# Attention's large loads issued by GpSimd, and the expert layer's second product in 384-column matmuls

### Which function is being tuned?

```python
h = _L0_tok_ref(x, ...)                       # patches, ff, attention, ff
h = _layernorm(h + _L0_attn_ref(h, ...))      # 12 heads of 16, softmax
h = _layernorm(h + _L0_ffn_ref(h, ...))       # one of 3 experts per image
# inside the expert layer
h = gelu(einsum('bth,ehf->betf', x, W1) + b1) # 192 -> 768
y = einsum('betf,efh->beth', h, W2) + b2      # 768 -> 192
out = einsum('beth,be->bth', y, w)            # weight of the chosen expert
```

### Which lines change?

In both attention stages the loads of x (from the third tile on) and of the residual are begun by GpSimd, in its second slot (the residual in the third slot of the first attention), and no longer by SyncE between its placements; x has a second semaphore for them. In the expert stage the two products of one chunk with the high part of the hidden values become one matmul of 384 columns (high and low weights side by side), whose two halves land in two halves of one accumulator; the low part's product is added to the first half. There are four accumulators instead of two, and two banks for the hidden products instead of three. VectorE adds the bias to the second half first, and then the first half to that, in two operations where one was.

```diff
-                def load_x(t, u):
-                    sp.wait_ge(s_v, 2 * (t - 1))
-                    sp.dma_start(x[:, u].bitcast(F32), state_in[:, :, bass.ds(t * TILE, TILE)]).then_inc(s_x[u], 16)
-                def load_res(t, u):
-                    need(sp, s_pj, (t - 1) * (4 if normed else 2))
-                    sp.dma_start(res[:, u].bitcast(F32), state_res[:, :, bass.ds(t * TILE, TILE)]).then_inc(s_res[u], 16)
...
+                    place_first(t + 1, 1 - u)
+                    place_rest(t + 1, 1 - u)
...
+                def loads_res(t, j):
+                    return j == (1 if normed else 2)
...
                     if value_before(t, j):
                         await_values(pool, *value_before(t, j))
+                    if j == 1 and not (isinstance(t, int) and t >= NT - 2):
+                        pool.wait_ge(s_v, 2 * (t + 1))
+                        pool.dma_start(x[:, u].bitcast(F32), state_in[:, :, bass.ds((t + 2) * TILE, TILE)]).then_inc(s_xp[u], 16)
                     if not (isinstance(t, int) and t >= NT):
                         pool.wait_ge(s_eh, n + 1)
                         need(pool, s_t, n - 1)
+                        if loads_res(t, j):
+                            need(pool, s_pj, (t - 1) * (4 if normed else 2))
                         nc.gpsimd.tensor_tensor(el[:, j % 2], ee[:, j % 2], eh[:, j % 2], ALU.subtract).then_inc(s_el, 1)
+                        if loads_res(t, j):
+                            pool.dma_start(res[:, u].bitcast(F32), state_res[:, :, bass.ds(t * TILE, TILE)]).then_inc(s_res[u], 16)
...
-    HB, AB, RING = 3, 3, 2 * NC
+    HB, RING = 2, 2 * NC
...
-        acc = [m.ps(f"acc{i}", [P, TILE]) for i in range(2)]
+        acc = [m.ps(f"acc{i}", [P, TILE]) for i in range(BLK)]
...
-                        nc.vector.tensor_tensor(ya[:], acc[j % 2][:, 0:D], w2[:, u, 2 * NC * D:].bitcast(F32), ALU.add).then_inc(s_ya, 1)
+                        nc.vector.tensor_tensor(yc[:], acc[j][:, D:2 * D], w2[:, u, 2 * NC * D:].bitcast(F32), ALU.add).then_inc(s_yc, 1)
+                        dve.wait_ge(s_yc, c)
+                        nc.vector.tensor_tensor(ya[:], acc[j][:, 0:D], yc[:], ALU.add).then_inc(s_ya, 1)
...
-                        need(pe, s_ya, BLK * b + max(j - 1, 0))
-                        o = acc[j % 2][:, 0:D]
+                        need(pe, s_ya, BLK * b + j + 1)
+                        o = acc[j][:, 0:2 * D].rearrange("p (k d) -> p k d", k=2)
...
-                            a, c = w2[:, u, D * f:D * f + D], w2[:, u, D * (NC + f):D * (NC + f) + D]
-                            nc.tensor.matmul(o, h, a, start=f == 0, stop=False)
-                            nc.tensor.matmul(o, h, c, start=False, stop=False)
-                            last = nc.tensor.matmul(o, l, a, start=False, stop=f == NC - 1)
+                            both = w2[:, u, 0:2 * NC * D].rearrange("p (k f d) -> p k f d", k=2, f=NC)[:, :, f]
+                            nc.tensor.matmul(o, h, both, start=f == 0, stop=False, skip_group_check=True)
+                            last = nc.tensor.matmul(o[:, 0], l, both[:, 0], start=False, stop=f == NC - 1, skip_group_check=True)
```

More of the change, by code:

```diff
@@ L654, in att_stage @@
         s_x, s_res = m.sems("x_loaded", 2), m.sems("res_loaded", 2)
+        s_xp = m.sems("x_loaded_by_pool", 2)
         s_one, s_pl, s_pre = m.sem("one"), m.sems("kq_placed", 3), m.sem("preloaded")
@@ L805, in place_rest @@
                         place_q(sp, u, 2, 2, TOK, s_pl[2])
-                def load_x(t, u):
-                    sp.wait_ge(s_v, 2 * (t - 1))
-                    sp.dma_start(x[:, u].bitcast(F32), state_in[:, :, bass.ds(t * TILE, TILE)]).then_inc(s_x[u], 16)
-                def load_res(t, u):
-                    need(sp, s_pj, (t - 1) * (4 if normed else 2))
-                    sp.dma_start(res[:, u].bitcast(F32), state_res[:, :, bass.ds(t * TILE, TILE)]).then_inc(s_res[u], 16)
-                def body(t, u):
[L818 to L824, removed]
+                def body(t, u):
+                    place_first(t + 1, 1 - u)
+                    place_rest(t + 1, 1 - u)
                 place_first(0, 0)
@@ L833, in _ @@
                 body(6, 0)
-                body(7, 1)
                 if preload:
@@ L1115, in project @@
                     xs = (x[:, u, 0], x[:, u, 1], x[:, u, 2])
-                    if j == 0:
-                        need(pe, s_x[u], 8 * (t - u) + 16)
+                    if j == 0 and isinstance(t, int) and t < 2:
+                        pe.wait_ge(s_x[u], 16)
+                    elif j == 0:
+                        pe.wait_ge(s_xp[u], 8 * (t - u))
                     first = isinstance(t, int) and t == 0
@@ L1377, in moe_stage @@
         ya = m.sb("ya", [P, D], F32)
+        yc = m.sb("yc", [P, D], F32)
         yb = m.sb("yb", [P, BLK, D], F32)
@@ L1393, in moe_stage @@
         s_hid, s_g, s_gh, s_gl, s_acc = (m.sem(n) for n in ("hidden", "gelu", "gelu_hi", "gelu_lo", "summed"))
+        s_yc = m.sem("corrected")
         s_wc, s_ya, s_yb, s_bs, s_ag, s_ve, s_rt, s_o = (m.sem(n) for n in
@@ L1452, in load2 @@
                     e = entry(sp, 2 * SLOTS + b, NE - 1)
-                    need(sp, s_ya, BLK * (b - 1))
+                    need(sp, s_ya, BLK * b if not (isinstance(b, int) and b < 2) else 0)
                     sp.dma_start(w2[:, u].bitcast(F32), second[:, bass.ds(e * W2C, W2C)]).then_inc(s_w2[u], 16)
@@ L1552, in finish @@
                         dve.wait_ge(s_acc, c)
-                        nc.vector.tensor_tensor(ya[:], acc[j % 2][:, 0:D], w2[:, u, 2 * NC * D:].bitcast(F32), ALU.add).then_inc(s_ya, 1)
-                        dve.wait_ge(s_ya, c)
+                        nc.vector.tensor_tensor(yc[:], acc[j][:, D:2 * D], w2[:, u, 2 * NC * D:].bitcast(F32), ALU.add).then_inc(s_yc, 1)
+                        dve.wait_ge(s_yc, c)
+                        nc.vector.tensor_tensor(ya[:], acc[j][:, 0:D], yc[:], ALU.add).then_inc(s_ya, 1)
+                        dve.wait_ge(s_ya, c + BLK)
                         nc.vector.scalar_tensor_tensor(out=yb[:, j], in0=ya[:], scalar=wc[:, j:j + 1], in1=xt[:, r, j, 0:D],
@@ L1586, in _ @@
                 nc.vector.memset(mark[:], 0.0).then_inc(s_o, BLK)
+                nc.vector.memset(mv[:, 0, 0:1], 0.0).then_inc(s_ya, BLK)
                 ready(0, 0)
```

### What did one profiled run look like?

How to read it: one execution, slowest core, us unless ns; L and a number is a source line. 1 busy time by engine, 2 the same in 40 slices (tenths; PEclk the granted TensorE clock), 3 DMA queues, 4 the chain that set the end, 5 groups by cost and what they waited for, 6 DMA issues and landing times. The chain is left out here.

```text
span 1175.4 us, 22743 instructions
## 1 busy us (share of the span) xinstructions
PE 928.9 (79%) x7402; PEld 808.7 (69%) x7402; DVE 727.9 (62%) x1610; ACT 506.4 (43%) x846; POOL 381.7 (32%) x398
## 2 busy tenths in 40 slices
PE   5893899945888888738999556988988734999993
PEld 5893688834777777627888446888887733889883
DVE  4995555523578787625666334888887642577773
ACT  3331333313566666513444233655555303544550
POOL 2342000004354554500222042566666400133332
PEclk9897899977999999968999877999999756899997
DMA  6442566433555555125666254444443005666641
GB/s 250 161 171 106 184 244 248 157 113 100 144 138 145 142 136 144 55 71 152 229 223 214 101 149 117 115 125 124 122 123 105 18 12 189 227 229 205 208 160 29
DMA packets 113612, 172.88 MB, mean 147 GB/s; under 512 B 61952, under 2 KB 71744, under 8 KB 108544
## 3 DMA queue, kind: packets, MB, share of 16 engines
q1 hardware_dynamic: 101888, 138.62, 38.2%
q0 software_dynamic: 11328, 33.11, 8.0%
q10 hardware_dynamic: 320, 0.20, 0.1%
HBM read 94.21 MB, written 40.85 MB: 115 GB/s over the span
## 5 line engine op out<-in xcount | busy, mean ns | idle before, releaser
L878 POOL TENSOR_TENSOR at_el<-at_ee,at_eh 128x768 f16<-128x768 f32 x64 | 106.1, 1657 | 191.8 <-ACT at_eh L971 142.6
L519 ACT ACTIVATE ff_g<-ff_hid,ff_bias 128x512 f32<-128x512 f32 x96 | 65.7, 689 | 146.8 <-PE ff_hid L78 146.8
L557 DVE CAST ff_gh<-ff_g 128x512 fp32r<-128x512 f32 x96 | 52.7, 549 | 95.9 <-ACT ff_g L519 95.5
L1144 PE MATMUL at_sc<-kb,q 128*128 128x256 f32 x192 | 61.7, 322 | 28.9 <-DMA q<-at_ks 22.0
L1210 PE MATMUL at_po<-vb,at_et 128*128 128x68 bf16 x1920 | 74.9, 199 | 4.6 <-DVE at_ot L1056 3.1
L584 PE MATMUL ff_acc<-ff_gh,ff_wh 128*128 128x512 f32 x192 | 76.3, 398 | 0.0
L856 POOL TENSOR_TENSOR vb<-at_vt,at_one 64x576 bf16<-64x576 bf16 x64 | 74.7, 1167 | 4.9 <-ACT at_vt L939 2.5
L586 PE MATMUL ff_acc<-ff_gl,ff_wh 128*128 128x512 f32 x192 | 76.0, 396 | 0.0
L1153 PE MATMUL at_sc<-at_mx,at_neg 128*128 128x512 f32 (+1 forms) x128 | 37.1, 373 | 49.1 <-DVE at_mx L1048 49.1
L585 PE MATMUL ff_acc<-ff_gh,ff_wl 128*128 128x512 f32 x192 | 75.5, 393 | 0.0
L1048 DVE TENSOR_REDUCE at_mx<-at_sc 128x12 fp32r<-128x768 f32 x64 | 61.1, 955 | 21.8 <-PE at_sc L1146 20.1
(11 more groups left out here) (271 smaller groups left out, 3032.5 us busy)
## 6 DMA issues: line engine op xcount, KB each, us to landing
mo_w<-expert_first SPq DMA_DIRECT2D x10, 1539.0 KB, 6.3
mo_w<-expert_second SPq DMA_DIRECT2D x10, 1248.0 KB, 8.1
pe_raw<-patches SPq DMA_DIRECT2D x8, 1536.0 KB, 6.6
ff_x<-x SPq DMA_DIRECT2D x16, 768.0 KB, 6.0
at_res<-x SPq DMA_DIRECT2D x16, 768.0 KB, 5.2
kb<-at_ks SPq DMA_DIRECT2D x368, 32.0 KB, 2.0
q<-at_ks SPq DMA_DIRECT2D x92, 128.0 KB, 4.6
x<-pe_out POOLq DMA_DIRECT2D x8, 768.0 KB, 3.9
```

The source lines that it names most:

```text
L519: nc.scalar.activation(g[:, n % HB], hid[n % HB][:], ACT.Gelu_apprx_tanh, bias=bias[:, f:f + 1]).then_inc(s_g, 1)
L878: nc.gpsimd.tensor_tensor(el[:, j % 2], ee[:, j % 2], eh[:, j % 2], ALU.subtract).then_inc(s_el, 1)
```

### How long did it take before?

| | before |
| --- | --- |
| median of 3 runs (lowest to highest) | 1175.4 us (1173.52 to 1185.0) |
| the profiled execution: time, and its span | 1177.02 us, 1175.4 us |
| TensorE matmuls, share of the span | 928.9 us, 79% |
| VectorE | 727.9 us, 62% |
| ScalarE | 506.4 us, 43% |
| GpSimd | 381.7 us, 32% |
| mean granted TensorE clock | 0.904 |

### What was expected?

The prediction expected VectorE's loop with ScalarE (about 15.6 us a block) to replace TensorE's (about 15.2 us) in the experts; gains of 5 us there and 3 us in attention, 8 us together, gave 1167 us, range 1156 to 1178.

### What happened to the run time?

New time over old: 1.0044, so close to no change.

The change makes the kernel slightly slower: 1182.53 us (median of 20 executions, 1177.17 to 1187.58) against 1178.4 us for the kernel before in the same comparison (20 executions, 1173.52 to 1185.03). The ratio is 1.0044, with a 95% interval of 1.0028 to 1.0059. The profiled execution of after took 1179.36 us and its span is 1177.8 us, 2.4 us over the 1175.4 us of before.

A forecast was written before the change was run, and what follows sets the result against it.

The forecast's parts named there:

- the 28 issues: Attention: GpSimd's issues of the moved 768 KB loads were to cost it 20 us, mostly in its idle time.
- the strongest way to be slower: GpSimd's issues and waits delay the exponential remainder per tile, VectorE's extra pass lengthens the expert loop: about 1188 us; slower 0.10.
- The earlier loads: Attention: loads leaving the queue that places keys and queries were to give 3 us; TensorE had waited 11.6 us.
- A chunk of the second product: Experts: with a 384-column matmul at 0.175 to 0.185 us, a chunk falls from 0.33 to about 0.29 us.
- the loop at about 15.6 us: Experts: VectorE's loop with ScalarE, about 15.6 us a block, was to replace TensorE's of about 15.2 us.
- The net gain: Experts: 6 us from the loop less 1 us of longer tail, 5 us in the sum.
- The loop: Experts: a net 0.7 us a block over nine blocks was to give 6 us.
- the tail: End of the experts: a longer tail was to take back 1 us.

### Why was the prediction wrong?

The prediction was 1167 us, between 1156 and 1178, from a gain of 5 us in the experts and 3 us in attention. The kernel became slower, 1182.53 us against 1178.4, a ratio of 1.0044 (1.0028 to 1.0059).

**Main cause.** GpSimd begins the residual's load right behind the subtraction that makes the low part of the exponentials, and there its issue of 0.77 to 0.80 us stands in front of what VectorE waits for. In a tile of the first attention two copies of values on VectorE grew from 2.92 to 3.65 us beside it; in the second the layer norm's reciprocal deviation, which GpSimd computes, came late, and VectorE waited 1.55 us for it instead of 0.73. VectorE takes one maximum of the scores in each of a tile's four slots, and the interval from the third maximum to the fourth shows the delay: it grew by 0.66 to 0.71 us in seven of the eight tiles of the second attention, and by 0.73 us or more in four of the first. With only that issue moved ahead of the subtraction, into time in which GpSimd idled, the kernel took 1165.06 us, ratio 0.9915 (0.9886 to 0.9945) to the kernel before, and these intervals became those of before again, but for one tile (7.99 us, 7.02 before, 8.70 with the whole change). With only the attention stages changed the kernel took 1187.57 us, ratio 1.0104, and with only the expert stage changed 1171.97 us, ratio 0.9948.

The delay itself is less than half of what the place of the issue cost. In one profiled execution each, the two attention stages took 18.2 us more with the whole change (274.8 and 274.2 us) than with the issue moved (265.0 and 265.8 us). The intervals from third to fourth maximum hold 7.4 us of it. Another 10.9 us lie in the intervals right behind them, from a tile's last maximum to the next tile's first (without the first tile), and there the granted clock was lower (0.78 or less in eight of twelve, against one of twelve with the issue moved); smaller differences cancel.

**The step that failed** was that the 28 issues, put at 20 us together, cost GpSimd this time "mostly in its idle time". Their size was nearly right: 16 issues of the residual took 12.5 us, and the 12 of x 9.4 us. The place was not read. GpSimd is busy only a third of the span, but its idle time lies in certain spots, in front of the subtraction, where it waits for ScalarE; behind the subtraction it has none in these slots. The prediction had named, as the strongest way to be slower, delays of the exponential remainder in each tile and an expert loop longer than before, 1188 us. The expert loop got shorter, and what was delayed was not the remainder but the work behind it.

**Attention's gain was there, and larger than forecast.** The earlier loads were put at 3 us. With the issue moved the kernel took 6.9 us less than with the experts changed alone (1165.06 against 1171.97 us). The residual's load no longer waits in SyncE's order behind the placement of keys and queries: TensorE's wait of 8.9 us for it in the first tile of the second attention disappeared, and the interval across it went from 16.29 to 8.46 us. It comes once, though, and the delay of about 0.7 us comes in eleven of the sixteen tiles: 4.8 us in seven tiles of the second attention alone. Part of the wait came back as another one: in this interval TensorE waited 2.7 us for the placed keys with the whole change, and 5.0 us with the issue moved, where the interval was 11.71 us.

**The experts went as forecast.** A chunk of the second product was put at 0.29 us and takes 0.29, and the loop at about 15.6 us, set by VectorE with ScalarE, where VectorE takes 15.3 to 15.5 in the steady blocks; in a block it waits 1.2 us for GpSimd's deviation and 0.3 us for ScalarE. The net gain was put at 5 us and measured at 5.3 by the medians, 6.1 by the ratio (0.9948, 0.992 to 0.9976). Two of its terms were mis-sized and cancel. The loop was to give 6 us and the tail to take 1. VectorE's loop does not hold TensorE back within these ten blocks: TensorE goes on at 14.9 to 15.0 us a block, and from its first matmul of the second products to its last it took 146.1 us before (starts at 1009.83 and 1155.96 us) and 133.2 after (1018.77 and 1151.99 us), 13 us less. The tail behind the last one grew by 6.4 us, from 19.4 to 25.8, since VectorE still works off what TensorE has finished.

**The clock costs as much again.** In the first attention of the profiled execution after, four intervals from a tile's last maximum to the next tile's first were 7.8 us long instead of 6.4, and in each of them the granted clock was 0.78 over the interval. A window view of one of them (tile 5), first after (us, busy us and count of the engines, granted clock, DMA share, GB/s):

```profile
450.70:458.49 7.79, 6.79 (x63) 6.19 (x64) 5.03 (x11) 3.66 (x6) 2.89 (x3) 0.78 0.25 86
```

and before:

```profile
440.29:446.69 6.40, 5.40 (x64) 4.93 (x65) 4.93 (x12) 3.99 (x8) 2.33 (x3) 1.00 0.62 184
```

TensorE had just waited longer for the late maximum. After:

```profile
451.70 0.59 PE L1150 MATMUL at_sc<-at_mx,at_neg 128*128 128x512 f32 x2 [2.28 <-DVE at_mx L1043]
...
455.16 0.63 PE L75 MATMUL at_pp<-at_ot,at_wh 128*128 128x512 f32 x1
...
456.32 0.39 PE L78 MATMUL at_pp<-at_ot,at_wl 128*128 128x512 f32 x1
```

and before:

```profile
441.29 0.59 PE L1153 MATMUL at_sc<-at_mx,at_neg 128*128 128x512 f32 x2 [1.54 <-DVE at_mx L1048]
...
443.65 0.39 PE L75 MATMUL at_pp<-at_ot,at_wh 128*128 128x512 f32 x1
```

The wait grew from 1.54 to 2.28 us, and some matmuls behind it ran at the lower of the two levels, 1.2 GHz (granted clock 0.50 from 452.80 to 456.20 us), 0.63 us instead of 0.39. In the second attention TensorE's wait at the same place grew from about 1.4 to 2.1 us, and four intervals there had a granted clock of 0.77 or less. Of the twelve such intervals (tiles 1 to 6 of both stages), this many had a granted clock below 0.8, in one profiled execution of each kernel:

| before | experts alone | issue moved | attention alone | whole change |
| --- | --- | --- | --- | --- |
| 1 | 2 | 1 | 5 | 8 |

The mean granted clock over all executions says the same: 0.898 over the 20 of the whole change and 0.907 over the ten with the issue moved, which differ in this issue's place alone; 0.900 over the ten with attention changed alone, 0.907 over the 25 of the kernel before beside them, and 0.9045 over the ten with the experts changed alone. So the place of the issue moves the clock. That it does so by the longer wait is likely but not shown: with the whole change ten of these intervals followed a wait of about 2.1 us or more, and seven of the ten had the lower clock; with attention changed alone it was four of eight. Not every long interval is the clock's: the kernel before had one of 7.87 us in its first attention at a granted clock of 1.00.

### What carries over to other kernels?

Before work is given to an engine because its busy share is low, look at which slot of its order the work enters: an issue of 0.8 us was free in front of a subtraction that waited for ScalarE and delayed about 0.7 us in eleven of sixteen tiles behind it, with a lower clock in the stretches that followed, and moving one statement turned a change of +0.4% into one of -0.85%. A wait that occurs once, however long, is weighed against a delay per tile by the number of tiles. A change with two halves is best timed as halves, for a loss of 10 to 12 us hid a gain of 5 to 6 us here.

### What did the runs show of the hardware?

GpSimd's issue of a DMA holds up a VectorE copy as a computing instruction of GpSimd does. The 64x576 bf16 copy took 0.304 us at its shortest in the first attention. Of the two copies in its tile 5 the first, beside the subtraction, took 1.75 us before and after; the second took 1.14 us before and 1.87 us with the issue there. The view of that line after (minimum, median and maximum in ns, first and last start):

```profile
L751 DVE COPY vb<-at_vt x2: 1748/1810/1872, 446.4 to 448.1; 64x576 bf16<-64x576 bf16 x2
```

and before:

```profile
L750 DVE COPY vb<-at_vt x2: 1140/1442/1745, 436.7 to 438.4; 64x576 bf16<-64x576 bf16 x2
```

The second copy began at 448.13 us, when the issue (447.88 to 448.65 us) had begun, and ended at about 450.0, although 0.3 us would have been enough for it. It had no turn in the 0.5 us that were left of the issue, nor beside GpSimd's next operation (448.67 to 449.83 us), and ended 0.17 us after that. The Trainium skill, "SBUF — State Buffer", section "SBUF: two separate sides", says that VectorE in its two-port modes and GpSimd share a pair of ports as an exclusive lock, held for a whole instruction, so that the loser waits instead of sharing. The trace agrees: the copy lengthens by the length of what stands ahead of it (0.73 us for an issue of 0.77), and not by a share. That an issue of a DMA counts among the operations that hold up VectorE is shown by the waiting here; that it does so through these ports is argued, not shown. The same section tells of VectorE starving the descriptors of a GpSimd DMA; no run here shows that, and what this trace shows is the opposite direction.
